# Attention and quantised feed-forward on eight cores: centring moved, value evictions moved to ScalarE, output products split

### Which function is being tuned?

```python
def _L0_attn_ref(x, Wq, bq, Wk, bk, Wv, bv, Wo, bo):          # 16 heads of 64
    q, k, v = projections of x (x @ Wq.T + bq, ...), by head
    q = _apply_rope(q, cos, sin)
    k = _apply_rope(k, cos, sin)
    scores = jnp.einsum('bhsd,bhed->bhse', q, k) * scale
    attn = jax.nn.softmax(scores, axis=-1)
    out = jnp.einsum('bhse,bhed->bhsd', attn, v)
    out = out.transpose(0, 2, 1, 3).reshape(b, l, e)
    return out @ Wo.T + bo

def _L0_ffn_ref(x, qweights, scales, biases, lora_a, lora_b, ln_gamma, ln_beta):
    # _dequant: (q / 7.5 - 1) * scale, one scale for 16 inputs
    # _qlora_linear: x @ w.T + bias + (x @ la.T) @ lb.T
    h = x
    for blk in range(3):
        y = _qlora_linear(h, weights 2 * blk)
        y = _layernorm(y, ln_gamma[blk], ln_beta[blk])
        y = jax.nn.gelu(y, approximate=False)
        y = _qlora_linear(y, weights 2 * blk + 1)
        h = y + h
    return h

x = L0_attn_x                                                  # (4, 4096, 1024) f32
x = x + _L0_attn_ref(_layernorm(x, axis=-1), ...)
x = x + _L0_ffn_ref(_layernorm(x, axis=-1), ...)
```

### Which lines change?

- First stage: the 16 evictions of V go from VectorE to ScalarE, two steps behind their products instead of three, with a semaphore of their own (v1_free); every later count of aux_free is lower by 16.
- Heavy units: in the matrices that open a feed-forward block, each second L unit centres 1024 columns (a sum, a scale, a subtraction). For a unit that ends at a block's boundary this centring moves from step 0 of the next block to its step 10, as does the store of the weights. A rope group moves from step 24 to step 21 of the second quarter.
- Last pair: the 8 chunks of an output product need eight heads' results, of which the eighth comes last. Ten products (P) now run with 7 chunks in earlier steps and are added to the residual, and their eighth chunk (F) follows as a use of its own with an addition of its own. The chunks of side work per quarter, with SEL as one, go from 16, 41, 57, 57 to 44, 44, 42, 49. Twenty products instead of 19 end inside the steps, and 12 instead of 13 run behind them. The additions of the bias to the residual start 6 steps earlier, and two rstd calculations of ScalarE move.

```diff
-OUT_CUTS = (0, 2, 4, 6, 8)
+PART = (0, 2, 3, 5, 6, 7)
+LAST = (7, 8)
 ONE = (0, 8)
 
 
 def plan_last():
 
+
     uses = [(0, "OB", 0, FIRST_CUTS), (5, "SEL", 0, ONE), (6, "OB", 1, CUTS)]
-    for q in range(1, 4):
-        s0 = 32 * q
-        if q > 1:
-            uses.append((s0, "O", 0, OUT_CUTS))
-        uses.append((s0 + 5, "SEL", 0, ONE))
-        if q > 1:
-            uses.append((s0 + 6, "O", 0, OUT_CUTS))
-            uses.append((s0 + 10, "O", 0, OUT_CUTS))
-        for n in (10, 14, 18, 22, 26)[q > 1:]:
-            uses.append((s0 + n, "O", 0, OUT_CUTS))
+    uses += [(12 + 5 * i, "P", i, PART) for i in range(4)]
+    uses += [(32, "P", 4, PART), (37, "SEL", 0, ONE), (38, "P", 5, PART), (43, "F", 0, LAST),
+             (44, "F", 1, LAST), (45, "P", 8, PART), (50, "F", 2, LAST), (51, "F", 3, LAST),
+             (52, "O", 6, CUTS), (57, "F", 4, LAST), (58, "F", 5, LAST), (59, "O", 7, CUTS)]
+    uses += [(64, "P", 9, PART), (69, "SEL", 0, ONE), (70, "P", 10, PART), (75, "F", 8, LAST),
+             (76, "F", 9, LAST), (77, "F", 10, LAST), (78, "O", 11, CUTS), (83, "O", 12, CUTS),
+             (88, "O", 13, CUTS)]
+    uses += [(96, "O", 14, CUTS), (101, "SEL", 0, ONE), (102, "O", 15, CUTS),
+             (107, "O", 16, CUTS), (112, "O", 17, CUTS), (117, "O", 18, CUTS),
+             (122, "O", 19, CUTS)]
     return uses
 
 
...
+    out = sum(row[2] in ("O", "F") for row in plan[7])
     return first, plan, n, out
 
 
...
+NV1 = 16
 
 
 def last_v_use(g):
...
+                                if order[u - 4][1] == "V":
+                                    t.wait_ge(v1_free, freed(u - 4)[0])
+                                else:
+                                    t.wait_ge(aux_free, freed(u - 4)[1])
...
+                def evict_v(s, arg, u):
+
+                    s.wait_ge(aux_full, u + 1)
+                    s.activation(vb[:, arg * 512:arg * 512 + 512], ybank(u), AF.Identity
+                                 ).then_inc(v1_free, 1)
 
                 def p1_act(s):
                     s.wait_ge(c_cols, 16)
...
+                        for u, (ko, kind, arg) in enumerate(order):
+                            if kind == "V" and ko + 2 == k:
+                                evict_v(s, arg, u)
+                    for u, (ko, kind, arg) in enumerate(order):
+                        if kind == "V" and ko + 2 >= 18:
+                            evict_v(s, arg, u)
...
                         if kind == "V":
-                            evict_proj(v, 0, kind, arg, u, ybank(u))
-                        elif kind == "N":
+                            return
+                        if kind == "N":
                             norm1_max(arg, u)
                         else:
...
-                    def out_mm(mm, u, i, f0, f1):
+                    def out_mm(mm, u, i, f0, f1, first, last):
 
                         tb, g, half = i // 8, i // 2, i % 2
-                        if f0 == 0:
-                            t.wait_ge(aux_free, u - 1)
-                            if i % 8 == 0:
+                        if first:
+                            t.wait_ge(aux_free, u - 1 - NV1)
+                            if i % 8 == 0 and f0 == 0:
                                 t.wait_ge(oT_ld[tb % 2], 16 * (tb // 2 + 1))
                         for f in range(f0, f1):
                             k0 = (g % 4) * 128
@@ -1134,15 +1159,15 @@
                                 lhs = oT[tb % 2][:, f * 512 + k0:f * 512 + k0 + 128]
                             ins = mm(t, xbank(u), lhs,
                                      wo[:, f * 1024 + half * 512:f * 1024 + half * 512 + 512],
-                                     f == 0, f == 7)
-                        if f1 == 8:
+                                     first and f == f0, last and f == f1 - 1)
+                        if last:
                             ins.then_inc(aux_full, 1)
 
...
-                            if kind == "O":
-                                out_mm(strips, u, arg, m0, m1)
+                            if kind in ("P", "F", "O"):
+                                out_mm(strips, u, arg, m0, m1, n == s0, n == s0 + ns - 1)
...
-                            out_mm(whole, NUSE + r, arg, 0, 8)
+                            out_mm(whole, NUSE + r, arg, 0, 8, True, True)
...
-                        if j in (896 + 64 + 20, 896 + 96 + 24):
+                        if j in (896 + 70, 896 + 112):
...
-                         (1, 24): ("K", 3, 3), (2, 10): ("Q", 0, 4), (2, 18): ("Q", 1, 5)}
+                         (1, 21): ("K", 3, 3), (2, 10): ("Q", 0, 4), (2, 18): ("Q", 1, 5)}
...
+                    def part_add(i, u):
+
+                        g, half = i // 2, i % 2
+                        c0 = g * 1024 + half * 512
+                        v.wait_ge(xb_done, g + 1)
+                        v.wait_ge(aux_full, u + 1)
+                        v.tensor_tensor(h[:, c0:c0 + 512], h[:, c0:c0 + 512], xbank(u),
+                                        ALU.add).then_inc(aux_free, 1)
 
...
-                            if half == 1:
-                                v.drain()
-                                v.reduce_sum(wsum[:, 0:1], Wf, axis=AX.X)
-                                v.drain()
-                                v.tensor_scalar(out=wsum[:, 1:2], in0=wsum[:, 0:1],
-                                                scalar1=-1.0 / D, scalar2=None, op0=ALU.mult)
-                                v.drain()
-                                v.tensor_scalar(out=wout[:, w0:w0 + 1024], in0=Wf,
-                                                scalar1=wsum[:, 1:2], scalar2=None,
-                                                op0=ALU.add).then_inc(w_done, 1)
+
+                    def w_center(unit):
+
+                        ci = unit // 2
+                        if ci // 8 % 2 == 1 or unit % 2 == 0:
+                            return
+                        w0 = (ci % 2) * 1024
+                        v.drain()
+                        v.reduce_sum(wsum[:, 0:1], Wf, axis=AX.X)
+                        v.drain()
+                        v.tensor_scalar(out=wsum[:, 1:2], in0=wsum[:, 0:1],
+                                        scalar1=-1.0 / D, scalar2=None, op0=ALU.mult)
+                        v.drain()
+                        v.tensor_scalar(out=wout[:, w0:w0 + 1024], in0=Wf,
+                                        scalar1=wsum[:, 1:2], scalar2=None,
+                                        op0=ALU.add).then_inc(w_done, 1)
 
...
                                     w_sum(arg, u)
+                                    if kt != 0:
+                                        w_center(arg)
...
-                                elif kind == "O":
+                                elif kind == "P":
+                                    part_add(arg, u)
+                                elif kind in ("F", "O"):
                                     out_add(arg, u)
...
+                            if kt == 10 and j >= 32:
+                                edge = use_at(p, n - 11) if n > 10 else use_at(p - 1, 127)
+                                if edge is not None and edge[2] == "L":
+                                    w_center(edge[3])
...
-                                elif kind == "L" and arg % 2 == 1:
+                                elif kind == "L" and arg % 2 == 1 and kt != 0:
                                     w_store(arg // 2)
-                                elif kind == "O" and arg % 2 == 1:
+                                elif kind in ("F", "O") and arg % 2 == 1:
                                     x2_store(arg // 2)
...
+                            if kt == 10 and j >= 32:
+                                edge = use_at(p, n - 11) if n > 10 else use_at(p - 1, 127)
+                                if edge is not None and edge[2] == "L" and edge[3] % 2 == 1:
+                                    w_store(edge[3] // 2)
...
-                            g_.wait_ge(exp_done, 896 + 20 + 5 * g + 2 * half)
+                            g_.wait_ge(exp_done, 896 + 14 + 5 * g + 2 * half)
```

More of the change, by code:

```diff
@@ L81, in make_plan @@
     n = sum(len(f) for f in first) + 8
-    plan, unit, out = [], 0, 0
+    plan, unit = [], 0
     for p in range(NPAIR):
@@ L90, in make_plan @@
                 unit += 1
-            if kind == "O":
-                arg = out
-                out += 1
             rows.append((s, len(cuts) - 1, kind, arg, n, cuts))
@@ L108, in o_use @@
     if i < NOUT:
-        return [row[4] for row in PLAN[7] if row[2] == "O"][i]
+        return [row[4] for row in PLAN[7] if row[2] in ("O", "F") and row[3] == i][0]
     return NUSE + [r for r, item in enumerate(REST) if item == ("O", i)][0]
 NFIRST = sum(len(f) for f in FIRST) + 8
+NV1 = 16
 def last_v_use(g):
@@ L182, in build_nc @@
         aux_free = sem("aux_free")
+        v1_free = sem("v1_free")
         wqk_ld = sems("wqk_ld", 2)
@@ L531, in build_nc, with freed @@
                 assert len(order) == NFIRST - 2
```

(15 more changed lines are left out.)

### What did one profiled run look like?

One profiled execution on the slowest core, in us unless ns is written; L12 is line 12 of the kernel. 1 busy time (PEld: TensorE's weight loads), 2 busy tenths in 40 slices (PEclk: granted clock), 3 DMA queues, 4 the chain that ended last, 5 costly groups with the idle time before them and its releaser, 6 DMA issues.

```text
span 1651.2 us, 46400 instructions; the slowest of 8 cores (1646.2 to 1651.2 us)
## 1 busy us (share of the span) xinstructions
PE 1570.1 (95%) x18007; PEld 616.6 (37%) x18007; DVE 888.6 (54%) x1453; ACT 1419.1 (86%) x1450; POOL 201.1 (12%) x280
## 2 busy tenths in 40 slices
PE   3869999999999999999999999888999999999999
PEld 2542243233234323323422432222334445445444
DVE  5864665654664675466566456422448453353353
ACT  5759999999999999999999999999995686676670
POOL 0231001100010000000000000004402102003200
PEclk9999999999999999999999999999999999999999
DMA  9724323333432433343243243256227528229923
GB/s 254 240 68 85 74 63 86 92 69 72 100 77 58 95 81 72 67 96 86 54 96 66 57 101 88 49 180 204 75 75 195 100 77 152 79 77 193 225 67 153
DMA packets 79316, 173.39 MB, mean 105 GB/s; under 512 B 9984, under 2 KB 33920, under 8 KB 78080
## 3 DMA queue, kind: packets, MB, share of 16 engines
q1 hardware_dynamic: 48960, 113.53, 21.4%
q0 software_dynamic: 30144, 56.90, 21.2%
HBM read 146.54 MB, written 33.03 MB: 109 GB/s over the span
## 4 chain that ended last, share of the span: by engine, by line
PE 81%; ACT 4%; DVE 3%; DVEq 2%; issue 2%; DMA 1%; ACTq 0%; SPq 0%
PE ps_m L1084 17%; PE ps_m L1067 17%; PE ps_x L295 17%; PE ps_m L896 10%; PE ps_m L926 10%; PE ps_m L1095 6%; ACT pp L1246 4%; PE ps_m L942 1%; PE ps_x L813 1%; DMA x2scr<-XT 1%; PE ps_x L290 1%; DVE wsum L1378 1%; DVEq L369 1%; DVEq L1347 1%; DVE prep L1372 0%
## 5 line engine op out<-in xcount | busy, mean ns | idle before, releaser
L1246 ACT ACTIVATE pp<-ps_m,biasM 128x1024 bf16<-128x1024 f32 x1024 | 1094.9, 1122 | 22.4 <-PE ps_m L1070 19.8
L1067 PE MATMUL ps_m<-qb,kb 64*128 64x512 bf16 x1024 | 394.9, 386 | 20.2 <-ACT pp L1246 14.0
L1084 PE MATMUL ps_m<-pp,vb 128*32 128x512 bf16 x4096 | 398.0, 389 | 0.6 <-DVE oraw L1278 0.5
L1070 PE MATMUL ps_m<-qb,kb 64*128 64x512 bf16 x1024 | 396.8, 388 | 0.0
L1067 PEld LDWEIGHTS ps_m<-qb,kb 64*128 64x128 bf16 x1024 | 94.5, 92 | 391.5 <-issue 391.2
L295 PE MATMUL ps_x<-XT,wqk 128*32 128x512 bf16 x2688 | 216.7, 383 | 5.7 <-DVE raw L330 5.7
L1095 PE MATMUL ps_m<-pp,mats 128*32 128x512 bf16 x2048 | 199.7, 380 | 0.0
L1084 PEld LDWEIGHTS ps_m<-pp,vb 128*32 128x32 bf16 x4096 | 99.9, 93 | 218.6 <-issue 218.5
L896 PE MATMUL ps_m<-prep,vb 128*128 128x512 bf16 x768 | 171.0, 379 | 0.0
L330 DVE TENSOR_SCALAR raw<-ps_x,cols 128x512 bf16<-128x512 f32 x89 | 66.7, 750 | 165.4 <-PE ps_x L295 164.5
L1576 POOL DMA_DIRECT2D prep<-qwT_in x96 | 50.8, 530 | 752.6 <-DVE prep L1348 752.6
(11 more groups left out here) (149 smaller groups left out, 1712.9 us busy)
## 6 DMA issues: line engine op xcount, KB each, us to landing
prep<-sT_in SPq DMA_DIRECT2D x96, 256.0 KB
XT<-rows_in POOLq DMA_DIRECT2D x48, 512.0 KB, 8.7
xt<-x_in SPq DMA_DIRECT2D x32, 512.0 KB, 7.8
prep<-qwT_in POOLq DMA_DIRECT2D x96, 128.0 KB, 4.3
w_bf<-wout SPq DMA_DIRECT2D x48, 256.0 KB, 4.4
swb<-raw SPq DMA_DIRECT2D x168, 64.0 KB, 2.3
XT<-x_in SPq DMA_DIRECT2D x16, 512.0 KB, 7.3
x2scr<-XT SPq DMA_DIRECT2D x16, 512.0 KB, 3.3
```

Source lines behind the costliest of these rows:

```text
L1067: t.matmul(ps_s[:, o0:o0 + 512], kb[0:64, k0:k0 + 128], qb_[0:64, q0:q0 + 512], start=True, stop=True, tile_position=(0, 0))
L1070: t.matmul(ps_s[:, o0 + 512:o0 + 1024], kb[64:128, k0:k0 + 128], qb_[64:128, q0:q0 + 512], start=True, stop=True, tile_position=(64, 0)).t ...
L1084: t.matmul(ps_o[32 * i:32 * i + 32, :], vb[:, v0 + 32 * i:v0 + 32 * i + 32], pp[:, h0:h0 + 512], start=(kt == 0), stop=(kt == 31), tile_po ...
L1246: s.activation(pp[:, (j % NPB) * 1024:(j % NPB) * 1024 + 1024], ps_s[:, (j % 2) * 1024:(j % 2) * 1024 + 1024], AF.Exp, bias=biasM[:, p % 2 ...
```

### What were the times without the change?

| | |
|---|---|
| time, median of 3 runs | 1651.99 us (1651.3 to 1652.5) |
| the profiled execution's own time | 1652.82 us |
| its span on the slowest core (5) | 1651.2 us; the cores lie between 1646.2 and 1651.2 |
| PE / ACT / DVE / POOL busy | 1570.1 / 1419.1 / 888.6 / 201.1 us |
| first exponential of the second stage | 122.2 us |
| last exponential starts | 1239.2 us |

### What was expected?

The prediction saw four places, each bound differently: VectorE in the first stage, ScalarE's pace in the last pair's first quarter. Savings 3 + 3 + 0 + 2 = 8 us, taken as 7, gave 1645.0 us, range 1639.5 to 1650.5.

### Did it help?

New time over old: 1.0065, so slower.

| | before | after |
|---|---|---|
| time, median (lowest to highest) | 1651.74 us (1651.23 to 1652.55) | 1661.94 us (1660.21 to 1664.74) |
| ratio after / before, 95% interval | | 1.0065 [1.0054, 1.0077] |
| the profiled execution's own time | 1652.82 us | 1660.21 us |
| spans of the eight cores in it | 1646.2 to 1651.2 us | 1647.8 to 1658.7 us |

The account below looks back on a forecast made before the run.

Parts of the forecast that it names:

- First stage: To 122 us: sixteen evictions, 10.9 us, go from VectorE to ScalarE; most comes back as ScalarE's own: 3 us off.
- Block boundaries: At block boundaries, centring moved behind TensorE's bias add mostly fits VectorE's 0.95 us idle at step 10: 3 us off.
- Last pair: Last pair's quarters, by interpolation: first loses about 2.5 us, second 0.4, last two gain 3: nothing in sum.
- Tail: After the last exponential: one output product fewer, its eight matmuls about 1.9 us: 2 us off.
- way to slower: ScalarE bounds the first stage (10.9 us whole), centring delays bias adds at nine boundaries 0.8 us each: about 1668; slower 0.05.

### Why was the prediction wrong?

**What made the kernel slower.** The prediction was 7 us faster; the kernel became 0.65% slower. The main cause is a rope group of VectorE (four operations on a group of K, whose two halves were swapped by four transfers before) that the change moved from step 24 to step 21 of every second quarter. With this one number put back the changed kernel took 1643.4 us instead of 1661.9 (ratio to the kernel before 0.9959 [0.9943, 0.9975] instead of 1.0065), and with this one number alone changed the kernel before went from 1650.4 to 1667.0 us (1.0102 [1.0086, 1.0118]). At step 21 the rope's input has not landed. The group's last bias add starts 20 us into the quarter, the four swap transfers are issued one after the other in 2.92 us, and the last lands about 5.9 us after that add started. VectorE, which works in program order, waited for it in seven new places (27.2 us in eight places in all, where before it was 2.4 us in one), and had the next projection's bias add behind the rope. So TensorE's waits for bias adds grew from 5.7 to 16.6 us, and the second quarters of pairs 1, 3, 4 and 6, which had no gain from another part of the change, took 1.9 to 2.9 us more each. Put back to step 24, the bias add comes first and the rope finds its data there; TensorE's waits fall to 3.9 us.

A single swap transfer of 64 KB took 2.2 us in the median from issue to landing in the trace of the kernel after. The Trainium skill, page "DMA: Bandwidth & Descriptors", section "Anatomy of one DMA — SWDGE (gpsimd) path", puts the fixed cost of one transfer at about 2.0 us, most of it the receipt of the last write; its fit for transfers issued by GpSimd gives an estimate of 2.15 us for 64 KB. The trace agrees, though these are issued by SyncE.

**The step that failed: the rope was left out.** The prediction added up four terms, for the first stage, the block boundaries, the last pair and the tail. The rope's move was in none of them, which puts it at nothing without a reason; it cost 16.5 us in the kernel before and 17.5 in the changed one (by the ratios). The trace of before had what was needed to price it. VectorE's free stretch there began 2.6 us after the start of the add that completes the group (318.83 to 321.38), and the next bias add came at 325.33. The four transfers were issued from 319.76 on, in 2.38 us, and one of them took 2.3 us in the median from issue to landing. By these numbers the last lands at about 324 us, and the four operations of 0.69 us would end near 327: an estimate, and past the bias add. So the rope could not be done in that stretch. The prediction's way to slower named ScalarE as a new limit and the centring as a delay; neither was the cause, as both of these changes were still in the kernel that took 1643.4 us.

**First stage (VectorE gives sixteen evictions to ScalarE), forecast 3 us off: right in kind, measured 3.9 us in the profiled execution** (mean of the cores), 5.3 to 5.6 in four of the five other kernels with this first stage and 4.2 in the fifth; with the first stage unchanged a second execution differed by 1.0. VectorE's busy time from 60 to 100 us fell from 37.5 to 32.2 us and ScalarE's rose from 30.6 to 37.5. ScalarE did not become the limit by its whole 10.9 us: an eviction takes it 0.60 us where VectorE took 0.68, and near the end it stands idle for products anyway (3.31 us before one of the evictions).

**Block boundaries (the centring moves from step 0 to step 10), forecast 3 us off: measured 0.2 us.** The gain where it was looked for is there: the three second quarters behind a heavy unit became 3.1 us shorter in sum, since their first bias add no longer stands behind the centring. The other six quarters behind a heavy unit had no such wait to lose, and five of them grew by 0.5 to 0.7 us each, 2.9 in sum, as at step 10 the centring stands before the eviction of the next use. The prediction took one boundary for the type of all nine, and counted 3 of TensorE's 5.7 us without asking what the work would delay at its new place: the centring takes 2.2 us (165.07 to 167.27 in the kernel after), and the idle time named for it was 0.95 us.

**Last pair, forecast nothing: measured 5.7 us off.** This step failed on the good side. The prediction interpolated by a quarter's sum of chunks: the first quarter 2.5 us longer, the second 0.4, the last two 3 shorter. (A straight line between its two rows, 16 chunks at 36 steps in 35 us and 57 at 31 in 36, gives 4.1 us for the first quarter; the 2.5 doesn't follow from them. By the two plans, with SEL as one, the first quarter goes from 17 chunks to 45, not from 16 to 44.) The starts of the score products show that the time is made step by step. In TensorE's timelines of the kernel before and then after, in the second quarter, the distance of two score products (line 1067, now 1092) is the length of a step:

```profile
1144.91 0.39 PE L1067 MATMUL ps_m<-qb,kb 64*128 64x512 bf16 x1
...
1146.21 0.39 PE L1067 MATMUL ps_m<-qb,kb 64*128 64x512 bf16 x1
...
1147.29 0.39 PE L1067 MATMUL ps_m<-qb,kb 64*128 64x512 bf16 x1
...
1148.59 0.39 PE L1067 MATMUL ps_m<-qb,kb 64*128 64x512 bf16 x1
```

```profile
1149.93 0.39 PE L1092 MATMUL ps_m<-qb,kb 64*128 64x512 bf16 x1
...
1151.02 0.39 PE L1092 MATMUL ps_m<-qb,kb 64*128 64x512 bf16 x1
...
1152.10 0.39 PE L1092 MATMUL ps_m<-qb,kb 64*128 64x512 bf16 x1
```

A step of two chunks takes 1.30 us when the denominator's sums are in it too (every second step) and 1.08 us when not; one chunk takes 1.08 and 0.87 us. Without chunks the step still takes about 1.0 us, the exponential's pace, so time lost in a full step is not won back in an empty one. By the plans, 34 of the last pair's steps had the denominator and two chunks before (without the first four steps of each quarter), and 18 after; in the traces of the slowest cores they took 1.30 us. 39 steps had no chunk before, and 6 after. So the second quarter became 2.1 us shorter with three chunks more, and the first lost 1.3 us, not 2.5. With the old last pair and the rope at step 24 the pair took 142.0 us, with the new one 136.4. In the times of these two kernels less of it is left, 1645.7 us against 1643.4; the stretch behind the pair takes back 0.9 of the 5.6 us, and in the two profiled executions the feed-forward blocks, whose code is the same, took back 2.2.

**Tail (one output product fewer behind the last exponential), forecast 2 us off: measured 1.6 us more.** The term took the product's 1.9 us of matmuls for the length of the stretch. But the last product inside the steps is now an odd one, which brings statistics and a normalisation with it, and the second of the two products before SEL is odd as well. Two such chains stand before the reciprocals instead of one. They start 9.4 us after the last exponential instead of 7.5 (it starts at 1244.28 after and at 1239.16 before), and TensorE waits 3.45 us for them. The reciprocals before and then after:

```profile
1246.66 3.38 DVE L1284 RECIPROCAL rec<-ps_x 128x128 f32<-128x128 f32 x4
...
1253.66 3.38 DVE L1309 RECIPROCAL rec<-ps_x 128x128 f32<-128x128 f32 x4
```

How long the stretch then takes hangs on TensorE's granted clock. Three cores of the changed kernel with the rope at step 24 had the same wait of 3.45 us and the same work; these are their stretches from the last exponential to the blocks, on cores 6, 3 and 7 in this order (PEclk is the granted clock, 1.00 for 2.4 GHz):

```profile
core 6: us, PE busy (x) PEld busy (x) DVE busy (x) ACT busy (x) POOL busy (x), PEclk, DMA share, GB/s
1226.66:1258.02 31.36, 26.27 (x188) 13.48 (x185) 26.09 (x43) 17.14 (x20) 7.02 (x8) 1.00 0.78 185
...
1228.60:1261.64 33.04, 28.27 (x193) 14.22 (x186) 26.19 (x43) 17.16 (x20) 7.02 (x8) 0.95 0.75 181
...
1229.35:1263.54 34.19, 29.42 (x193) 14.47 (x185) 26.19 (x43) 17.16 (x20) 7.02 (x8) 0.90 0.75 173
```

The changed kernel and its variants with this tail (the rope or the centring put back, or both) have 32 cores in all. The five whose clock stayed at 1.00 took 31.4 us; 19 with a mean of 0.95 took 32.6 to 33.0, and eight with 0.90 took 34.1 to 34.3. In the kernel before, the four cores at 1.00 took 31.5 to 31.7 us and the four at 0.95 took 31.9 to 32.1. So at full clock the stretch is shorter by only 0.2 to 0.3 us with one product fewer, where the reciprocals start 1.9 us later. The loss of 1.6 us in the mean goes with falls of the clock, which came on all eight cores of the changed kernel's profiled execution and went with a longer stretch there than before. With the rope at step 24 and SEL moved one product ahead the reciprocals started after 6.5 us, and the stretch was 31.0 us on every core, with a fall of the clock or without. That is 0.8 us less than the mean before, not 2.

**The size of the loss.** In the profiled execution the mean of the cores rose by 5.5 us and the time by 7.4; the medians of the runs differ by 10.2. The profiled execution is the fastest of the five after the change. Over the five the mean of the cores' spans was 1655.4 us, 6.8 above the profiled execution of before. The slowest core lay 4.3 to 7.8 us above the mean of its execution, where before it was 2.6, so about 3 us of the loss are spread between the cores. VectorE's wait depends on when a transfer lands, and differs by core: pair 4's second quarter took 35.9 to 39.2 us, where it had taken 35.03 on all. The time is that of the slowest of eight.

The sum by parts with the rope put back, from the means of the cores, is -5.4 for the first stage, +0.1 for pairs 0 to 6, -5.7, +1.2 and, for the blocks, +1.0: -8.7 us before rounding; measured by time it is 7.1 us off. Without the rope's move the forecast of 7 us off would have been met, but by luck, as its terms have other sizes: 3, 3, 0 and 2 off were forecast for the first stage, the boundaries, the last pair and the tail.

### What carries over to other kernels?

Price every line of a diff that moves an operation ahead in an in-order engine's program, small ones first: find the landing time of its input and what stands behind it. Where work is packed into steps that another engine paces, cost it per step against the pace, as full steps lose time that empty ones can't give back. When a count of units changes, look at which of them carry extra work (here the odd ones), as the order may matter more than the count. Before a term for a stretch of waits is believed, look at the granted clock of each core in it: here the same wait of 3.45 us stood in a stretch of 31.4 us on one core and of 34.2 us on another.

### What did the hardware show?

TensorE's granted clock falls to 1.2 GHz for a while behind the last exponential, around TensorE's wait for VectorE. In the changed kernel that wait of 3.45 us ends 12.9 us after the last exponential has started, and the falls began after 11.9 to 13.4 us on its eight cores. After the same wait on the same code, two of eight cores with the rope at step 24 kept the full clock; their stretch to the blocks took 31.4 us, and that of the others 32.6 to 34.2. Right behind the wait seven matmuls of 128x512 took 3.14 us in the changed kernel's slowest core, and 1.67 us at full clock. With SEL earlier TensorE waited 2.34 and then 1.65 us on the five cores that kept the full clock, and 2.34 and 0.67 us on the profiled core, whose clock fell 7.3 us after the last exponential; all eight took 31.0 us. There the slower matmuls only filled a wait.

The same code of the feed-forward blocks took from 376.4 to 383.2 us on one core or another. The cores that kept the full clock in it took 376.4 to 379.3, those with one stretch or more at 1.2 GHz 379.4 to 383.2, and one with 10 us at a granted clock of 0.81 took 380.5. The mean of a kernel's eight cores lay between 377.1 us (no core with such a stretch) and 380.8 us (five with one or more, and one of these and another with one at 0.81). The first stretch at 1.2 GHz begins some 12 to 15 us into the blocks. What sets these off, where waits and code are alike, was not tested, and their cost is as large as the side effects looked for here.
